# The first table of a four-layer graph network made from the first loads, and the gathers of its pass of maxima opened around the edges' structure

**Profiler page.** One profiled execution on the slowest core, in us unless ns is written; L12 is line 12 of the kernel. 1 busy time (PEld: TensorE's weight loads), 2 busy tenths in 40 slices (PEclk: granted clock), 3 DMA queues, 4 the chain that ended last, 5 costly groups with the idle time before them and its releaser, 6 DMA issues. The chain is left out here.

```text
span 5266.9 us, 121026 instructions
## 1 busy us (share of the span) xinstructions
PE 3324.1 (63%) x44777; PEld 2779.8 (53%) x44778; DVE 3567.6 (68%) x7913; ACT 1232.2 (23%) x1847; POOL 2169.3 (41%) x2082
## 2 busy tenths in 40 slices
PE   0554444333499746699766997769963666019991
PEld 0343333322399722599625996249963555018881
DVE  3479998873655359755497554975543999458885
ACT  0111111112266410366303663026630000000000
POOL 0677777761111110411204111131114777777772
PEclk9765555557799879799897998879985555559995
DMA  3458888880377529677496774977753777444441
GB/s 67 103 155 258 258 253 279 260 258 13 126 282 283 183 74 263 219 283 282 165 269 223 277 281 164 254 221 276 283 179 91 220 223 216 137 127 126 123 117 46
DMA packets 475102, 1042.52 MB, mean 198 GB/s; under 512 B 79929, under 2 KB 261647, under 8 KB 443800
## 3 DMA queue, kind: packets, MB, share of 16 engines
q1 hardware_dynamic: 390488, 885.19, 51.9%
q0 software_dynamic: 66368, 119.17, 9.1%
q10 hardware_dynamic: 17856, 32.51, 1.6%
HBM read 816.33 MB, written 225.20 MB: 198 GB/s over the span
## 5 line engine op out<-in xcount | busy, mean ns | idle before, releaser
L731 POOL DMA_INDIRECT rows<-table,idx_now x1568 | 1575.4, 1005 | 520.6 <-issue 454.1
L1378 DVE TENSOR_TENSOR me<-hi_hot,e 128x2000 bf16<-128x2000 bf16 x720 | 820.9, 1197 | 631.8 <-DMA hi_hot<-m_d 520.4
L1406 ACT COPY mix<-ps 128x500 f32<-128x500 f32 x960 | 950.9, 1154 | 711.8 <-PE ps L1438 710.3
L1438 PEld LDWEIGHTS ps<-me,lo_hot 128*128 128x128 bf16 x28800 | 776.6, 96 | 81.4 <-DVE me L1378 47.4
L1438 PE MATMUL ps<-me,lo_hot 128*128 128x50 bf16 x28800 | 783.1, 186 | 52.0 <-DVE me L1378 44.1
L1454 PE MATMUL ps<-mix,y 128*128 128x240 f32 x3000 | 646.0, 370 | 3.8 <-issue 3.8
L1454 PEld LDWEIGHTS ps<-mix,y 128*128 128x128 f32 x3000 | 557.4, 190 | 38.2 <-issue 4.8
L1501 POOL DMA_INDIRECT agg<-by_item,to_node x120 | 159.4, 1328 | 909.4 <-ACT by_item L1395 872.1
L1061 DVE TENSOR_SCALAR lo_hot<-iota_l,lo_s 128x128 bf16<-128x128 bf16 x2400 | 411.3, 286 | 0.0
L1207 PE MATMUL ps<-ident,rows 128*128 128x128 f32 x784 | 201.5, 408 | 325.2 <-DMA rows<-table,idx_now 324.9
L1849 DVE SCALAR_TENSOR_TENSOR prod<-hi_b,hi_p,ps 96x784 bf16<-96x784 bf16 x384 | 391.7, 1020 | 6.8 <-DMA hi_b<-hi_d 4.6
(11 more groups left out here) (406 smaller groups left out, 4670.1 us busy)
## 6 DMA issues: line engine op xcount, KB each, us to landing
lo_hot<-l_d SPq DMA_DIRECT2D x240, 1280.0 KB
hi_hot<-m_d SPq DMA_DIRECT2D x240, 500.0 KB
l_d<-lo_hot SPq DMA_DIRECT2D x120, 640.0 KB
lo_b<-lo_d SPq DMA_DIRECT2D x192, 392.0 KB, 6.2
hi_b<-hi_d SPq DMA_DIRECT2D x192, 294.0 KB, 5.1
scan_d<-back SPq DMA_DIRECT2D x196, 256.0 KB, 3.7
ahead<-rows ACTq DMA_DIRECT2D x124, 256.0 KB
early<-ahead SPq DMA_DIRECT2D x124, 256.0 KB
```

Of the source, the lines that this page charges most:

```text
L731: nc.gpsimd.indirect_dma_start(out=self.rows[:, t, :], out_offset=None, in_=table, in_offset=bass.IndirectOffsetOnAxis(ap=self.idx_now[:, ...
L1378: last = v.tensor_tensor(me[:, s, n], hi_hot[:, s], self.e3[:, n, ch * CI:(ch + 1) * CI].rearrange("p (n t) -> p n t", t=2).unsqueeze(2).t ...
L1406: nc.scalar.copy(mix[:, g % 2, :, :, b * BI:(b + 1) * BI].rearrange("p h r i -> p i h r"), ps[:, at:at + BI * HIREL].rearrange("p (i h r) ...
L1438: last = nc.tensor.matmul(ps[:, at:at + HIREL], lo_hot[:, s, item, :], me[:, s, part, item // 2, :, item % 2], start=part == 0, stop=part ...
```

**Old kernel.**

| what | value |
|---|---|
| median of 3 runs | 5270.24 us (5266.15 to 5280.96) |
| profiled execution, its own time | 5268.7 us |
| span in the profile | 5266.9 us |
| TensorE, VectorE, ScalarE, GpSimd busy | 63%, 68%, 23%, 41% |
| mean granted TensorE clock | 0.777 of full speed |
| HBM traffic | 198 GB/s over the span |
| gathers of rows by GpSimd (two passes) | 1568, busy 1575.4 us, idle before them 520.6 us |

**Reference program.**

```
def _L0(x, edge_index, W_in_w, W_in_b, ...):
    src, dst = edge_index[0], edge_index[1]
    h = x @ W_in_w + W_in_b
    diff = h[src] - h[dst]
    seg_max = segment_max(diff, dst, num_segments=n)
    counts = segment_sum(ones_like(dst), dst, num_segments=n)
    max_diff = where((counts > 0)[:, None], seg_max, 0.0)
    h = concatenate([h, max_diff], -1) @ W_upd_w + W_upd_b
    ...
x = layernorm(x + L0(x, ...));  x = layernorm(x + L1(...))   # sums
x = layernorm(x + L2(...));     x = layernorm(x + L3(...))   # attention
```

**Modification.** x, its first weight, its bias and the sources are loaded first of all; the other edge lists and weights are issued behind them with a semaphore of their own (`listed`). The table is made next, with the sources' indices (`idx_a`) worked out between its product and its turn back. Only then comes the edges' structure. A block is held open around it and around the pass of maxima; the pass's gathers are written into that block ahead of the structure, and ScalarE's first staging of indices with them. The ring (`rows`, `idx_now`) is allocated outside both. The structure's seven loads of edge lists are issued together, only the ranks are loaded on their own after their store; small iotas and casts move to where the table is made, and the store of the window bases is waited for only ahead of its load back.

```
-    def load(self, pairs, wait=True):
+    def load(self, pairs, wait=True, arrived=False):
         with self.stage() as block:
             @block.sync
             def _(sp):
+                if arrived:
+                    sp.wait_ge(self.loaded.sem, self.loaded.at)
                 for to, of in pairs:
                     sp.dma_start(to, of).then_inc(self.loaded.sem, 16)
...
+        first = [(wide(self.srcx[0:E]), wide(a["src"])), (row(self.srcx[E:]), zi[:])]
+        pairs = [(wide(self.dstx[1:E + 1]), wide(a["dst"])),
...
-        self.load(pairs)
+        return first, pairs
...
     def _edge_structure(self, by_b, by_c):
+        rank_c = self.sb("rank_c", [CT, CH, P])
+        src_c, dst_c = (self.sb(n, [CT, CH, P], I32) for n in ("src_c", "dst_c"))
+        next_c = self.sb("next_c", [CT, CH], I32)
+        rank_d = self.dram("rank_d", [EP])
+        with self.scope():
+            self._segments(by_b, by_c, src_c, dst_c, next_c, rank_d)
+        self.load([(rank_c[:], by_c(rank_d))])
+        self._by_tile(by_c, rank_c, src_c, dst_c, next_c)
...
+            self.load([(cur[:], by_b(self.dstx[1:EP + 1])), (prev[:], by_b(self.dstx[0:EP])), (nxt[:], by_b(self.dstx[2:EP + 2])),
+                       (self.w1_b[:], by_b(self.w1x)), (src_c[:], by_c(self.srcx)), (dst_c[:], by_c(self.dstx[1:EP + 1])),
+                       (next_c[:].unsqueeze(2), by_c(self.dstx[1 + P:1 + P + EP])[:, :, 0:1])])
...
-                       (by_c(self.lo_d), lo16[:]), (by_c(self.hi_d), hi16[:]), (by_c(self.rel_d), rel16[:])])
-        self.load([(self.window[:], window_d)])
-        self.src_a, self.hi_a = self.y[:, 0:TILES], self.y[:, TILES:2 * TILES]
-        self.c_to_a([(self.rel_a[:], rel_f), (self.src_a[:], src_f), (self.hi_a[:], hi_f)])
-
-        @self.dve_steps
-        def _(link):
-            link(v.tensor_copy(self.idx_a[:], self.src_a[:]))
-            link(v.tensor_copy(self.hi16_a[:], self.hi_a[:]))
+                       (by_c(self.lo_d), lo16[:]), (by_c(self.hi_d), hi16[:]), (by_c(self.rel_d), rel16[:])], wait=False)
+        self.c_to_a([(self.rel_a[:], rel_f), (self.hi16_a[:], hi_f)])
+        self.load([(self.window[:], window_d)], arrived=True)
...
-    def _gathers(self, block, table, wait_free, tile0=0, iters=ITERS, shares=None):
+    def _gathers(self, block, table, wait_free, tile0=0, iters=ITERS, shares=None, stored=False):
...
-            pool.wait_ge(self.loaded.sem, self.loaded.at)
+            if not stored:
+                pool.wait_ge(self.loaded.sem, self.loaded.at)
...
                 with self.scope():
                     t1, = self.nodes("t1")
...
+                    first, lists = self.edge_lists(ends, zi)
+                    with self.nc.allow_non_contiguous_dma(reason="biases of 128 values as columns"):
+                        self.load([(view(x)[:, 0:NT - 1, :], a["x"][0:(NT - 1) * P, :].rearrange("(i p) f -> p i f", p=P)),
+                                   (view(x)[0:TAIL, NT - 1, :], a["x"][(NT - 1) * P:N, :]),
+                                   (w_in[:], a["L0_gnn_W_in_w"]), (b_in[:], column(a["L0_gnn_W_in_b"])), *first], wait=False)
...
+                        @block.sync
+                        def _(sp):
+                            sp.wait_ge(self.loaded.sem, self.loaded.at)
+                            sp.dma_start(src_c[:], by_c(self.srcx)).then_inc(self.loaded.sem, 16)
+                            with nc.allow_non_contiguous_dma(reason="biases of 128 values as columns"):
+                                for to, of in lists + later:
+                                    sp.dma_start(to, of).then_inc(self.listed.sem, 16)
+                                    self.listed.up(16)
+                    self.pool_done.up(4)
+                    self.loaded.up(16)
                     self.turn(t1, x)
                     self.linear_t(h_t, [(w_in[:], t1)], b_in[:])
+                    with nc.Block() as block:
+                        @block.vector
+                        def _(dve):
+                            dve.wait_ge(self.loaded.sem, self.loaded.at)
+                            self.link(dve, v.tensor_copy(src_f[:], src_c[:]))
+                    self.c_to_a([(src_a[:], src_f)])
+
+                    @self.dve_steps
+                    def _(link):
+                        link(v.tensor_copy(self.idx_a[:], src_a[:]))
                     self.turn(y, h_t)
                     self.store_table(y)
-                self.max_pass(self.table)
+                    with nc.Block() as block:
+                        @block.sync
+                        def _(sp):
+                            sp.wait_ge(self.listed.sem, self.listed.at)
+                            sp.wait_ge(self.loaded.sem, self.loaded.at)
+                with nc.Block() as block:
+                    turned0 = self.rows_turned.at
+                    self._gathers(block, self.table, lambda pool, i, g: pool.wait_ge(self.rows_turned.sem, turned0 + i * NG + g + 1), stored=True)
+
+                    @block.scalar
+                    def _(sc):
+                        for g in range(NG):
+                            self._stage(0, g)
+                    self.open = block
+                    with self.scope():
+                        self._edge_structure(by_b, by_c)
+                    self.max_pass()
+                    self.open = None
+                self.number_nodes()
```

More of the change, by code:

```diff
@@ L103, in rows_view, with view_last @@
     return t[:].rearrange("p (i f) -> p i f", f=D)
+def view_last(t):
+    return rows_view(t)[:, NT - 1, :]
 def column(t):
@@ L130, in __init__ @@
         self.loaded, self.stored = signal("loaded"), signal("stored")
+        self.listed = signal("listed")
         self.v_kept = signal("v_kept")
@@ L493, in _, with edge_tables @@
                 dve.wait_ge(self.dve_done.sem, self.dve_done.at)
-    def edge_lists(self):
-        nc, a = self.nc, self.a
+    def edge_tables(self):
         self.dstx = self.dram("dstx", [EP + 2 + P], I32)
@@ L511, in edge_lists @@
         self.m_d = self.dram("m_d", [P, ITEMS * HIREL], BF16)
+    def edge_lists(self, ends, zi):
+        nc, a = self.nc, self.a
         pad = EP - E
-        ends = self.sb("ends", [1, pad + 2], I32)
-        zi = self.sb("zi", [1, pad], I32)
         @self.dve_steps
         def _(link):
+            link(nc.vector.memset(view_last(self.x), 0.0))
             link(nc.vector.memset(ends[0:1, 0:1], -1))
@@ L523, in edge_lists @@
         wide = lambda v: v.rearrange("(a n) -> a n", a=16)
-        pairs = [(wide(self.dstx[1:E + 1]), wide(a["dst"])), (wide(self.srcx[0:E]), wide(a["src"])),
+        first = [(wide(self.srcx[0:E]), wide(a["src"])), (row(self.srcx[E:]), zi[:])]
+        pairs = [(wide(self.dstx[1:E + 1]), wide(a["dst"])),
                  (wide(self.wx[0:E]), wide(a["edge_weight"])),
@@ L527, in edge_lists @@
                  (row(self.dstx[0:1]), ends[0:1, 0:1]), (row(self.dstx[E + 1:EP + 2]), ends[0:1, 1:]),
-                 (row(self.srcx[E:]), zi[:]),
                  (row(self.wx[E:]), self.zeros[0:1, 0:pad]), (row(self.w1x[E:]), self.zeros[0:1, 0:pad])]
@@ L563, in edge_work, with _segments @@
             self.sb(n, [CT, CH]) for n in ("first_i", "next_i", "first_n", "next_n"))
-        self.node_p = self.sb("node_p", [P, NT])
+        self.node_p, self.tile_f, self.item_p = self.sb("node_p", [P, NT]), self.sb("tile_f", [CT, CH]), self.sb("item_p", [P, NGI])
         self.key16, self.lo_s = self.sb("key16", [P, ITEMS], BF16), self.sb("lo_s", [P, ITEMS])
[L566 to L569, removed]
     def _edge_structure(self, by_b, by_c):
         nc = self.nc
+        rank_c = self.sb("rank_c", [CT, CH, P])
+        src_c, dst_c = (self.sb(n, [CT, CH, P], I32) for n in ("src_c", "dst_c"))
+        next_c = self.sb("next_c", [CT, CH], I32)
+        rank_d = self.dram("rank_d", [EP])
+        self.neg_d = self.dram("neg_d", [EP], BF16)
+        with self.scope():
+            self._segments(by_b, by_c, src_c, dst_c, next_c, rank_d)
+        self.load([(rank_c[:], by_c(rank_d))])
+        self._by_tile(by_c, rank_c, src_c, dst_c, next_c)
+    def _segments(self, by_b, by_c, src_c, dst_c, next_c, rank_d):
+        nc = self.nc
         cur, prev, nxt = (self.sb(n, [P, J], I32) for n in ("cur", "prev", "nxt"))
-        self.load([(cur[:], by_b(self.dstx[1:EP + 1])), (prev[:], by_b(self.dstx[0:EP])), (nxt[:], by_b(self.dstx[2:EP + 2])),
-                   (self.w1_b[:], by_b(self.w1x))])
+        with nc.allow_non_contiguous_dma(reason="784 first edges, once"):
+            self.load([(cur[:], by_b(self.dstx[1:EP + 1])), (prev[:], by_b(self.dstx[0:EP])), (nxt[:], by_b(self.dstx[2:EP + 2])),
+                       (self.w1_b[:], by_b(self.w1x)), (src_c[:], by_c(self.srcx)), (dst_c[:], by_c(self.dstx[1:EP + 1])),
+                       (next_c[:].unsqueeze(2), by_c(self.dstx[1 + P:1 + P + EP])[:, :, 0:1])])
         b = dict(self.b, start=self.sb("start", [P, J]), end=self.sb("end", [P, J]))
```

(78 more changed lines are left out.)

**Predicted.** GpSimd's gathers were taken to bound the pass of maxima. The seventeenth gather moving from 171 to 136 us gains 35 us, less 4 us of first-round waits: -31 us, so 5239 us, between 5222 and 5256.

**Effect.**

| | median us | lowest to highest | runs |
|---|---|---|---|
| before | 5274.87 | 5266.15 to 5286.52 | 16 |
| after | 5257.07 | 5249.26 to 7299.02 | 16 |

One run after, of 7299.02 us, stands apart; the other 15 end at 5270.18 us, and their median is 5256.20 us.

The account below looks back on a forecast made before the run.

Parts of the forecast that it names:

- GpSimd sets the pace of the pass of maxima from its start: In the pass of maxima: 672 gathers of about 0.97 us bound it; it ends earlier by as much as the seventeenth gather.
- the loss in the first rounds: Start of the pass: GpSimd waits for index staging and freed slots in the first rounds; 4 us taken off the gain.
- the time until the seventeenth gather: From kernel start to the first gather needing a freed ring slot: 171 us before, 136 after, 35 us earlier.
- the structure's first load: Start of the edges' structure, behind the table's store: forecast at 62 us.
- The way from the first turn to the table's store: Making the table: turn, product and turn back take 17 us, the sources' turn about 4 us in between.
- in the structure: Edges' structure: 72 us instead of 81.5, with loads in one go, three casts gone, last store not waited for by itself.
- between the structure and the seventeenth gather: Entry to the pass: scan buffers and the first turn add 2 us, from 134 to 136 us.
- The first turn: Making the table, at the kernel's start: the first turn begins near 32 us.
- x, its weight and the sources were to land: First loads: x and the sources issued near 5.5 us instead of 21.88, landing in about 16 us, by 21.5.
- issuing the remaining loads: Behind the first loads, in the same block: SyncE issues the loads left over in some 11 us.
- The ring is filled off the path: Beside the structure: sixteen early gathers fill the ring by 83 us, off the path.
- The feared other side: VectorE's full middle sets the pass's end and structure loads stretch: 5275 us; chances 0.14 within 0.3%, 0.03 slower.

**Why the gain was about half of the forecast.**

**The main cause.** The forecast held that GpSimd sets the pace of the pass of maxima from its start, so that the pass would end earlier by as much as the seventeenth gather came earlier. That is not so in the first rounds. While pieces of the item numbers are made, VectorE's scan, reading and building (about 11 us) and TensorE's products (9 to 11 us) follow each other, and a round from the second on takes 24.4 to 25.9 us, where its sixteen gathers take 20. The ring holds just one round. Before, the scans began with a nearly empty ring, so GpSimd could run ahead of them for two rounds before it felt this; after, the ring is full at the first scan, the lead is used up, and the excess reaches GpSimd at once. The advance of 27.2 us at the seventeenth gather was down to 18.8 us at the forty-ninth and 17.5 us at the last. With nothing changed but that the building begins two rounds later, the advance grew over the same gathers, from 28.7 to 30.6 us, and was 24.6 us at the last.

Counted by the scans, the same 18.8 us are: 13.7 us by which the first scan comes earlier, and 6.4 us because the first round, its rows all there, takes 22.0 instead of 28.4 us; 1.3 us are lost in the round behind it, which took 25.9 instead of 24.6 us. These 1.3 us are the clock's: in that round the first 21 products took 6.14 us after the change (from 181.60 us) and 4.81 us before (from 201.72 us), and the rest of the products took the same. The round ahead of it had the short form after the change too (columns are the stretch in us, its length, busy time (and count) of TensorE's matmuls, its weight loads, VectorE, ScalarE and GpSimd, granted clock, DMA share and GB/s):

```profile
157.02:161.83 4.81, 4.81 (x23) 2.26 (x22) 0.67 (x1) 0.68 (x2) 3.77 (x4) 0.93 0.83 200
181.60:187.74 6.14, 6.14 (x23) 2.62 (x22) 0.68 (x1) 0.68 (x2) 4.71 (x5) 0.72 0.75 172
```

Time multiplied by granted clock is 4.5 and 4.4 us, nearly the same. Before the change 6.14 us occur too, from 226.30 us, only in another round.

With the gathers held back until the pass began, the gain at the last gather was 9.4 us; the sixteen early gathers are worth the other 8.1 us of 17.5, although they take GpSimd 20 us.

**The step that failed** is thus the step that GpSimd sets the pace from the seventeenth gather on, with the loss in the first rounds put at 4 us. It was 8.4 us over two rounds and 9.7 us by the end of the pass. The forecast had read it off a stretch that starts at 230 us, where the groups show GpSimd hardly waiting. Between 170 and 330 us, before, the same group had 11.4 us of waits for staged indices at 114 gathers, against 9.7 us at 672, and the shape of a round, not the sum of the waits, tells why.

This step is the largest single part of what is missing, but less than half of it. The forecast gain was 31 us and the gain at the last gather 17.5 us. Of the 13.5 us between them 5.7 were lost in this step (9.7 instead of 4). The other 7.8 us never arose: the seventeenth gather came 27.2 us earlier instead of 35.

**A second term was too small: the time until the seventeenth gather**, forecast at 136 us, was 143.9 us. Of the 8 us:
- 2.4 us until the structure's first load, which was issued at 64.4 instead of 62 us. The way from the first turn to the table's store took 24.0 us instead of 21, and 0.6 us came back because the structure began 8.0 us behind the store's issue, where 8.6 was allowed. Most of the 3 us is the turn back of y, which took 5.5 us after and 2.9 us before. The views by stretch show the granted clock (columns as above), first one line of the kernel before, then three of the kernel after:

```profile
138.00:142.00 4.00, 2.92 (x25) 2.72 (x25) 2.27 (x4) 1.76 (x3) 0.00 (x0) 1.00 0.00 0
```

```profile
32.00:38.50 6.50, 5.57 (x25) 5.20 (x25) 2.36 (x4) 3.04 (x4) 0.00 (x0) 1.00 0.27 62
44.60:50.00 5.40, 0.87 (x7) 0.69 (x8) 2.40 (x4) 0.34 (x1) 0.00 (x0) 0.86 0.00 0
50.00:56.00 6.00, 5.50 (x25) 5.19 (x25) 2.36 (x4) 1.76 (x3) 0.00 (x0) 0.56 0.00 0
```

  The sources' indices were put between the product and the turn back. There TensorE is busy for 0.87 of 5.4 us, and then turns y with a granted clock of 0.56, mostly the lower level of 1.2 GHz, where it had all of 2.4 GHz before. No run put the indices elsewhere, so that their place is the reason is read from the traces and not tried. The view is no guide before its first recorded change near 48 us: it lists 1.00 for the first turn too, whose 25 turns took 5.57 us, as long as they took before at 0.52. The Trainium skill, "TensorE: Matmul & The Clock Gate", section "What's actually happening", says that the throttled state is the default and that recent activity of the array lifts it; the turn back agrees, with 5.50 us at 0.56 against 2.92 us at 1.00 for the same 25 turns.
- 3.3 us in the structure, 75.3 us from its first load to the first step of the pass (64.40 to 139.68) instead of 72. Putting its loads together saved nothing. They took 14.4 us and the ranks on their own 3.7 us, 18.1 in all, where the two sets of before took 8.0 and 9.0 us, each from the first issue to VectorE's first step. Without gathers beside them the seven took 12.7 us, so 1.7 us of it is contention. The Trainium skill, "DMA: Bandwidth & Descriptors", section "Issuing engines are not separate DMA queues", says that transfers from different issuing engines interleave on the same 16 DMA engines; the 1.7 us agree with it. At its end the structure loads back the window bases, which are stored with three other lists from 128.5 us on; the load back is issued only at 137.75 us, and VectorE is idle for the last 3.8 us.
- 2.2 us between the structure and the seventeenth gather (4.2 instead of 2).

**What was right, and what was luck.** The first turn was forecast at 32 us and came at 32.4, but two errors cancelled there. x, its weight and the sources were to land about 16 us after their first issue, and 11 us were allowed for issuing the remaining loads. SyncE was past its wait for them at 16.1 us, 10.5 us after the first issue, and then needed 15.8 us for the rest, 5.6 of them for two loads of one weight that had taken it 0.9 us before. The ring is filled off the path, as forecast. From the forty-ninth gather on the gain does arrive at the end nearly whole: 18.8, 19.2 and 17.5 us at the 49th, the 513th and the last gather, where VectorE's full middle lies between. The feared other side, that the middle eats the gain, showed only in the run with the building moved two rounds later, where 2.3 us went between the 513th and 545th gather.

**On how such a stage is read.** The Trainium skill, "Perfetto Trace Analysis", section "Optimization Strategy", says that the most-contended engine can change over a kernel, and that within each such regime the gaps of the engine should be traced to what ends them. Here the rounds with items, from 145 to about 270 us, and those after 300 us are two such regimes of one loop: in the first the round takes 25 us and GpSimd has gaps of 1.7 to 3.2 us, in the later ones about 20.5 us with hardly a gap.

**What stays open.** The measured gain of the whole kernel, 12 to 21 us, agrees with 17.5 us at the end of the pass. The whole-kernel times of the four changed kernels overlap in their intervals, so they don't rank them; the order rests on one trace of each, and in two of them the structure began 1.1 and 1.3 us earlier than with the change alone, though the edit touches nothing ahead of it. That the structure's 75.3 us and the 4.2 us behind it were longer than allowed is read from the trace; no run took them apart further than the loads.

**What to carry to other kernels.**

A producer that runs ahead into a ring gains at most what its consumer can use, and a ring filled before the consumer starts is slack spent, not slack won. To price it, take the consumer's time of each of the first rounds, not the mean of the loop, and count from the consumer's first step. If the first rounds carry extra serial work, let a few plain rounds go ahead of it: here that was worth 5.7 us at the end of the pass, beside 8.1 us for the early gathers themselves. The medians of the whole kernels show 3 us of it, which is inside their spread.

**What the runs showed of the hardware.**

Eleven indirect gathers issued beside seven loads of edge lists made these only 1.7 to 1.8 us longer (14.4 against 12.5 to 12.7 us). A stretch of 5.4 us in which TensorE worked for 0.87 us was followed by turns at a granted clock of 0.56, and they took 2.6 us longer than the same turns directly behind a product (5.50 against 2.92 us). The same 21 products of 480 columns took 4.81 us at a granted clock of 0.93 and 6.14 us at 0.72. The part of the program that the change doesn't touch differed by 6.7 us between the two profiled runs (4100.8 us from the pass's last gather to the end before, 4107.5 after), so single spans can't judge a change of 0.3%. Corrected by how far each profiled run lay from its kernel's median, this part is 4107.0 and 4106.6 us.
